# Dealing the shared tasks of a mixture-of-experts layer among its routed tasks, and checking each gather's rows by choice and tile

## The chip, the cores and the metric

The kernel runs on one core of a Trainium2 chip. The time is device microseconds of one execution, and lower is better. TensorE (PE) multiplies matrices, VectorE (DVE) and ScalarE (ACT) work on tiles, GpSimd (POOL) issues the indirect DMAs that scatter and gather rows, and SyncE (SP) and ScalarE issue the plain DMAs. Each engine has its own queue of instructions and works it off in order; the engines meet at semaphores.

## The reference

One transformer layer over 2 batches of 1024 tokens of 256 values, all in float32: causal attention with 16 heads of 128, then a mixture of 32 experts of which each token takes 8, and one shared expert of width 256.

```python
def layer(x):                                   # x: (2, 1024, 256)
    x = x + attention(layernorm(x))             # 16 heads, causal softmax, W_O
    f = layernorm(x)
    idx, w = route(f)                           # sigmoid, bias, best 4 of 8 groups, best 8 experts
    coeff = zeros(T, 32).at[arange(T)[:, None], idx].add(w)
    out = sum over e of coeff[:, e] * ((silu(f @ gate[e].T) * (f @ up[e].T)) @ down[e].T)
    shared = (silu(f @ shared_gate.T) * (f @ shared_up.T)) @ shared_down.T
    return x + out + shared
```

## The kernel before, in words

Attention runs over pairs of heads, batch 0 and then batch 1, and takes the first 1000 us or so. The routing of batch 0 is woven into the pairs of batch 1; that of batch 1 is woven into the first 36 steps of the expert stage.

**Rows by expert.** For each batch, every token row is scattered (L670, POOL) to eight slots of a table in HBM, `xs`, one per chosen expert, sorted by expert. An expert's slots are rounded up to tiles of 128 rows, and an expert without tokens still has one tile. There is room for 96 tiles per batch. The eight choices of a token are ordered by slot, so choice 0 lies early in the table and choice 7 late. Batch 1 has its experts in reversed order.

**Tasks.** The expert stage is a list of 112 tasks, numbered g (`TASKS`, L100). A routed task ("m") takes two tiles of `xs`, 48 tasks per batch. A shared task ("s") takes 128 tokens through the shared expert, 8 per batch. The order is 8 shared tasks of batch 0 (g 0 to 7), 48 routed of batch 0 (8 to 55), 48 routed of batch 1 (56 to 103) and 8 shared of batch 1 (104 to 111). Step n of every engine's list holds A (gate and up products and Silu of task n+2), E (transposes of the rows of task n+4, routed tasks only), B (transpose of the hidden values of task n+1) and C (the down product of task n), as `step_items` writes it (L123). C of a routed task is copied by ScalarE (L1176), and each pair of tasks is stored back to `xs` (L1150). C of a shared task is added by VectorE to the sum `acc` (L1525). The Silu of each task is one ScalarE instruction at L1158.

**Weights.** SyncE loads experts into a ring of 8 slots (L518, L519), 512 KB and 128 KB each. A load waits until the expert that held the slot is done (`until_done`, L521), and the load before must have landed before the next but one is issued: `relay` and `again` (L504, L509) wait for it and tell TensorE through `s_w`. The two halves of the shared expert use ring slots 6 and 7 at the start, and are loaded into the ring once more at the end.

**Gathers and sums.** For every batch, choice k and tile t of 128 tokens, POOL gathers the 128 result rows from `xs` (`gather`, L737; the DMA is L741) into one of 64 landing tiles. Before the eight gathers of one choice, POOL checks that the rows are stored: it loads the largest slot of that choice into a register (L753), works out how many stores that means for each of the four output buffers and waits for them (L756), and counts up `s_need` (L757). Every second gather waits for a task to be done (`behind_task`, L733, a semaphore wait at L735): gather i of both batches, 0 to 127, behind task 47 + i // 2. Every fourth waits until its landing tile was used. VectorE multiplies each gathered tile by its coefficient and adds it to `acc` (`combine`, F items, L1538), for batch 0 two a step from step 62 on. For batch 1 VectorE takes tiles 0 to 4, five products a step from step 103 on, and TensorE sums tiles 5 to 7 with diagonal matrices (D items, `add_gathered`, L1069), three a step from step 104 on. VectorE adds those last three sums (S items, L1609), and SyncE stores the output (L558).

Of the kernel before, what the change touches and what calls it, by code (L numbers as in the profile page):

```python
# [99 lines left out]
TASKS = [("s", 0, NT), ("m", 0, PT), ("m", 1, PT), ("s", 1, NT)]  # L100
TAIL = 36
COMBINE = NT + PT + 6
LAST_ROUTED = NT + B * PT - 1
# [3 lines left out]
YQ, XQ, GATHERS = 4, 4, 64  # L107
# [3 lines left out]
def task(g):  # L111

    for what, b, n in TASKS:
        if g < n:
            return what, b, g
        g -= n


def is_rows(g):
    return NT <= g < NT + B * PT  # L120
# [27 lines left out]
def tail_items():  # L148


    result, late = [], [("F", 1, k * NT + t) for k in range(TOPK) for t in range(BY_DVE)]
    for n in range(TAIL, NTASK):
        if n >= LAST_ROUTED:
            result += late[:BY_DVE]
            del late[:BY_DVE]
        result += step_items(n)
        if n >= COMBINE and 2 * (n - COMBINE) < NT * TOPK:
            result += [("F", 0, 2 * (n - COMBINE)), ("F", 0, 2 * (n - COMBINE) + 1)]
        if n > LAST_ROUTED:
            result += [("D", t, n - LAST_ROUTED - 1) for t in range(BY_DVE, NT)]  # L160
    return result + late + [("S", t, 0) for t in range(BY_DVE, NT)]
# [114 lines left out]
def build(nc, ctx, x, w_a, w_b, w_o, router, bias, experts, out):  # L276
# [3 lines left out]
    def sem(name):  # L280
        return ctx.enter_context(nc.semaphore("s_" + name))
# [37 lines left out]
    number_int = sb("number_int", [1, TILES], mybir.dt.int32)[:, :]  # L319
    number, owner = sb("number", [1, TILES]), sb("owner", [1, TILES])  # L320
    need = [sb(f"need{b}", [1, TOPK], mybir.dt.int32) for b in range(B)]
# [35 lines left out]
    below_ring = sb("below_ring", [P, 12 * D])  # L357
    ring_cols = sb("ring", [P, RING * WC], F32R)
    down_cols = sb("ring_down", [P, RING * D])
    ring_down = [down_cols[:, n * D:(n + 1) * D] for n in range(RING)]  # L360
    ring = [ring_cols[:, n * WC:(n + 1) * WC] for n in range(RING)]
    later = sb("later", [P, 6 * D])
# [5 lines left out]
    yg += [t[:, n * D:(n + 1) * D] for t, count in ((later, 6), (below_ring, 12), (raw_a, 4)) for n in range(count)]  # L368
# [16 lines left out]
    worst_of = [w[0:1, P + 80:P + 80 + TOPK] for w in sheet]  # L385
# [36 lines left out]
    s_y, s_y_out, s_y_add = sem("y"), sem("y_out"), sem("y_add")  # L422
    s_ys = [sem(f"ys{n}") for n in range(YQ)]
# [19 lines left out]

    def y_done(b, t):

        return 2 * NT + b * TILES + t
# [4 lines left out]
    def _(sp):  # L451
# [52 lines left out]
        def relay(idx):  # L504

            sp.wait_ge(s_ring[(idx - 2) % RING], 32 * (idx // RING) + 32)
            sp.sem_inc(s_w, 1)

        def again(place):  # L509

            slot = (-1 - place) % RING
            loads = sum((idx - 2) % RING == slot for idx in range(2 + E))
            sp.wait_ge(s_ring[slot], 32 * (loads + place // RING))
            sp.sem_inc(s_w, 1)  # L514
# [11 lines left out]
        for idx in range(2 + E):  # L526
            if idx == 0:
                sp.wait_ge(s_tables, 1)
            elif idx == 2:
                relay(1)  # L530
                sp.wait_ge(s_pv, PV0 + NP * TRS)
            elif RING <= idx < RING + 2:
                sp.wait_ge(s_y, y_done(0, 0))
            elif idx >= RING + 2:
                until_done(0, idx - 2 - RING)
            load((idx - 2) % RING, E + idx if idx < 2 else idx - 2)
            if idx not in (0, 2):
                relay(idx - 1)
        relay(2 + E - 1)

        for place in range(RING, E):
            if place == RING:
                sp.wait_ge(s_tables, 2)
            until_done(1, E - 1 - (place - RING))
            load((-1 - place) % RING, E - 1 - place)
            if place > RING:
                again(place - 1)
# [4 lines left out]
        again(E + 1)  # L552
# [13 lines left out]
    def _(pool):  # L566
# [166 lines left out]
        def behind_task(g):  # L733

            pool.wait_ge(s_y, 2 * g + 2)  # L735
# [14 lines left out]
        for b in range(B):  # L750
            pool.wait_ge(s_x_free, X_NEED[b])
            for k in range(TOPK):
                quad = pool.value_load(need[b][0:1, k:k + 1], min_val=0, max_val=TILES * P - 1) >> 9  # L753
                for n in range(YQ):
                    stored = ((quad + (YQ - n)) >> 2) + b * PT // 2 // YQ
                    pool.wait_ge(s_ys[n], stored * 16 + YS0)  # L756
                pool.sem_inc(s_need, 1)  # L757
                for t in range(NT):
                    i = b * NT * TOPK + k * NT + t
                    if i >= GATHERS and i % 4 == 0:  # L760
                        pool.wait_ge(s_acc, i - GATHERS + 4)
                    if i % 2 == 0:
                        behind_task(GATHER_FROM + i // 2)
                    gather(b, k * NT + t)

    @block.tensor
    def _(pe):
# [154 lines left out]
        def gate_up(g):  # L922


            what, b, i = task(g)
            if g < 2:

                pe.wait_ge(s_exp, NP * ROWS + EXP0 - 1 + g)
            if what == "s":
                if i == 0:  # L930
                    pe.wait_ge(s_w, 2 if b == 0 else 2 + E + E - RING + 2)
                if i == 0 and b == 1:
                    pe.wait_ge(s_x_free, X_TOKENS)
                weights[g] = ring[RING - 2:] if b == 0 else [ring[RING - 1], ring[RING - 2]]
                downs[g] = ring_down[RING - 2:] if b == 0 else [ring_down[RING - 1], ring_down[RING - 2]]
                at = slice(b * S + i * P, b * S + (i + 1) * P)
                rows = [[(xT_hi[:, d, at], xT_lo[:, d, at]) for d in range(ND)]] * 2
            else:
                if i == 0:
                    pe.wait_ge(s_tables, b + 1)  # L940
                first, second = expert(b, 2 * i), expert(b, 2 * i + 1)
                at = [e & (RING - 1) if b == 0 else (e & (RING - 1)) * -1 + (RING - 1) for e in (first, second)]
                weights[g] = [ring_cols[:, bass.ds(a * WC, WC)] for a in at]
                downs[g] = [down_cols[:, bass.ds(a * D, D)] for a in at]
                pe.wait_ge(s_w, second + (3 if b == 0 else 3 + E - RING))
                pe.wait_ge(s_xs_lo, g - NT + 1)
                cuts = [[slice((j * ND + d) * P, (j * ND + d + 1) * P) for d in range(ND)] for j in range(2)]
                rows = [[(xs_hi[g % 2][:, c], xs_lo[g % 2][:, c]) for c in cut] for cut in cuts]
            for j in range(2):
                hi, lo = [weights[g][j][:, at:at + GU].rearrange("p (m d i) -> p d m i", m=2, d=ND)  # L950
                          for at in (0, GU)]
                to = ps_gu[g % 2][:, j * 2 * I:(j + 1) * 2 * I].rearrange("p (m i) -> p m i", m=2)
                for d in range(ND):
                    last = three(to, *rows[j][d], hi[:, d], lo[:, d], d == 0, d == ND - 1)
            last.then_inc(s_gu, 1)

        def transpose_rows(g):


            _, b, i = task(g)  # L960
            u = g - NT
# [20 lines left out]
        def down(g):  # L982

            what, _, _ = task(g)
            if g == NTASK - 1:
                pe.wait_ge(s_hT_out, g + 1)
            if g == 0:
                pe.wait_ge(s_bank_free, BANK0 + NP * BANKED)
            elif g == 1:
                pe.wait_ge(s_z_lo, NP * 4)  # L990
            else:
                before, b2, i2 = task(g - 2)
                if before == "s":
                    pe.wait_ge(s_y_add, b2 * NT + i2 + 1)
# [7 lines left out]
            if what == "s":  # L1002
                last.then_inc(s_y, 2)
# [75 lines left out]
    def _(act):  # L1079
# [73 lines left out]
        def moe(kind, g):  # L1153
            what, b, i = task(g)
            u = g - NT
# [8 lines left out]
            elif kind == "B":  # L1164
                act.wait_ge(s_hT, g + 1)
                if g >= 2:
                    act.wait_ge(s_y, 2 * g - 2)
                act.activation(hT[g % 2], ps_hT, ACT.Copy).then_inc(s_hT_out, 1)
                if 3 <= u < B * PT and u % 2:
                    store_rows(u // 2 - 1)  # L1170
            elif kind == "C" and what == "m":
                act.wait_ge(s_y, 2 * g + 2)
# [7 lines left out]
            elif kind == "E":  # L1180
                act.wait_ge(s_xT, u + 1)
                act.wait_ge(s_gu, g - 1)
                act.activation(xs_hi[g % 2], ps_xT[u % 2], ACT.Copy).then_inc(s_xs_hi, 1)
# [52 lines left out]
    def _(dve):  # L1236
# [271 lines left out]
        def moe(kind, g):  # L1508
            what, b, i = task(g)
            u = g - NT  # L1510
# [8 lines left out]
            elif kind == "C" and what == "s":  # L1519
                if g == 0:  # L1520
                    dve.wait_ge(s_bank_free, BANK0 + NP * BANKED)
                dve.wait_ge(s_y, 2 * g + 2)
# [3 lines left out]
            elif kind == "E":  # L1526
                dve.wait_ge(s_xs_hi, u + 1)
                dve.tensor_tensor(xs_lo[g % 2], ps_xT[u % 2], xs_hi[g % 2].bitcast(F32),
# [25 lines left out]
        def pair(b, p, order, x_before):  # L1554
            for kind, k, n, m in walk(order):
# [101 lines left out]
```

## Time and profile before

| what | us |
|---|---|
| median of three runs | 1384.3 |
| lowest and highest of the three | 1380.64 and 1385.85 |
| the profiled execution's own time | 1384.66 |
| its span, first to last instruction | 1382.9 |
| TensorE busy | 1319.4 |
| VectorE busy | 910.0 |
| ScalarE busy | 734.4 |
| GpSimd busy | 571.2 |

All rows come from one profiled execution. A time is counted from the start of the span. A busy time sums instructions of one engine; register, branch and semaphore instructions on an engine's queue are not in it. Such instructions appear under the engine's name with a q, as POOLq. In a row of the timeline, square brackets say how long the engine stood idle before it and what ended that.

### The profile page before, as it was taken

The numbers are of one execution on the slowest core, as the hardware profiler recorded it, in microseconds if no ns is written. First come the engines' busy times: TensorE is split into PE (matmuls) and PEld (weight loads), VectorE is DVE, ScalarE is ACT, GpSimd is POOL, SyncE is SP. The second block draws the span as 40 slices with busy tenths as digits, with TensorE's granted clock in tenths as the row PEclk, the third lists the DMA queues.
The fourth block names the chain that finished last, engine by engine and source line by source line (L and its number), as shares of the span: only waits on it lengthen the run. The fifth ranks groups of instructions, "written<-read, shape, count | busy, mean of one in ns | idle before, by whom it ended". The sixth has DMA issues, their size and how long they took to land.

```text
span 1382.9 us, 28575 instructions
## 1 busy us (share of the span) xinstructions
PE 1319.4 (95%) x8578; PEld 1171.3 (85%) x8578; DVE 910.0 (66%) x1875; ACT 734.4 (53%) x1688; POOL 571.2 (41%) x587
## 2 busy tenths in 40 slices
PE   5999999999999899999989999999989998989998
PEld 4888888988889787888778888888878997879996
DVE  5666666666666968677886666666767742346645
ACT  2555555555555555454545555555535664546663
POOL 5535535254330404032135446353000764646575
PEclk9999999999999999999999999999999999999999
DMA  3252645525352000000001111011136999999984
GB/s 120 84 176 87 197 143 172 174 83 195 120 190 95 28 5 28 5 27 20 13 20 66 42 61 62 29 46 57 62 129 197 384 397 340 325 351 383 392 278 124
DMA packets 128822, 197.29 MB, mean 143 GB/s; under 512 B 10464, under 2 KB 100064, under 8 KB 128736
## 3 DMA queue, kind: packets, MB, share of 16 engines
q1 hardware_dynamic: 65328, 111.35, 23.8%
q10 hardware_dynamic: 51120, 51.26, 10.8%
q0 software_dynamic: 12288, 33.57, 6.8%
q8 instruction: 50, 0.82, 0.2%
q14 instruction: 36, 0.29, 0.1%
HBM read 109.10 MB, written 87.03 MB: 142 GB/s over the span
## 4 chain that ended last, share of the span: by engine, by line
PE 85%; DVE 7%; DMA 4%; ACT 2%; issue 1%; SPq 1%; POOL 0%; POOLq 0%; ACTq 0%; DVEq 0%
PE ps_s L773 9%; PE ps_t L832 8%; PE ps_s L775 8%; PE ps_s L774 8%; PE ps_x L773 6%; PE ps_x L774 6%; PE ps_x L775 6%; PE ps_z L773 5%; PE ps_z L775 5%; PE ps_z L774 5%; DMA ring_down<-experts_dram 3%; PE ps_t L998 3%; PE ps_z L998 3%; PE ps_s L967 3%; PE ps_t L773 2%; PE ps_t L774 2%
## 5 line engine op out<-in xcount | busy, mean ns | idle before, releaser
L1108 ACT ACTIVATE prob<-ps_s,neg_max 128x128 f32<-128x128 f32 (+7 forms) x256 | 189.6, 742 | 249.6 <-DVE neg_max L1304 248.4
L1319 DVE TENSOR_TENSOR pT_lo<-ps_t,pT_hi 128x512 fp32r<-128x512 f32 (+2 forms) x320 | 189.6, 603 | 104.9 <-ACT pT_hi L1124 101.3
L1124 ACT ACTIVATE pT_hi<-ps_t 128x512 fp32r<-128x512 f32 (+2 forms) x320 | 161.5, 533 | 95.1 <-PE ps_t L832 94.9
L1304 DVE TENSOR_REDUCE neg_max<-ps_s 128x1 f32<-128x128 f32 (+7 forms) x256 | 186.6, 748 | 8.2 <-PE ps_s L775 6.9
L670 POOL DMA_INDIRECT xs<-xn,slots x128 | 128.6, 1004 | 126.6 <-PE ps_z L998 63.0
L832 PE MATMUL ps_t<-ident,prob 128*128 128x128 f32 x1152 | 170.5, 273 | 7.7 <-DVE pT_lo L1319 3.6
L832 PEld LDWEIGHTS ps_t<-ident,prob 128*128 128x128 f32 x1152 | 136.8, 140 | 30.6 <-DVE pT_lo L1319 5.7
L773 PE MATMUL ps_s<-k_hi,q_hi 128*128 128x512 f32 (+2 forms) x384 | 154.7, 403 | 0.0
L773 PE MATMUL ps_s<-ring,a_hi 128*128 x384 | 126.5, 330 | 15.8 <-SPq L514 8.9
L1516 DVE TENSOR_TENSOR h<-sg,ps_s 128x256 f32<-128x256 f32 x112 | 47.1, 420 | 135.8 <-ACT sg L1158 135.4
L585 POOL TENSOR_TENSOR a_hi<-raw_a,zero 128x512 fp32r<-128x512 f32 x32 | 33.4, 1043 | 243.5 <-PE ps_x L775 158.4
L775 PE MATMUL ps_s<-k_hi,q_lo 128*128 128x512 f32 (+2 forms) x384 | 133.7, 348 | 0.0
L774 PE MATMUL ps_s<-k_lo,q_hi 128*128 128x512 f32 (+2 forms) x384 | 132.7, 346 | 0.0
L773 PE MATMUL ps_z<-pT_hi,v_hi 128*128 128x512 f32 (+2 forms) x320 | 121.8, 381 | 0.5 <-DVE pT_lo L1319 0.5
L775 PE MATMUL ps_z<-pT_hi,v_lo 128*128 128x512 f32 (+2 forms) x320 | 115.5, 361 | 0.0
L774 PE MATMUL ps_z<-pT_lo,v_hi 128*128 128x512 f32 (+2 forms) x320 | 115.4, 361 | 0.0
L774 PE MATMUL ps_s<-ring,a_hi 128*128 x384 | 109.3, 285 | 0.0
L775 PE MATMUL ps_s<-ring,a_lo 128*128 x384 | 109.0, 284 | 0.0
L1158 ACT ACTIVATE sg<-ps_s 128x256 f32<-128x256 f32 x112 | 43.1, 385 | 123.0 <-PE ps_s L775 122.1
L1334 DVE SCALAR_TENSOR_TENSOR acc<-ps_t,inv_sum,acc 128x256 f32<-128x256 f32 x256 | 108.2, 474 | 0.2 <-PE ps_t L775 0.2
L773 PEld LDWEIGHTS ps_s<-ring,a_hi 128*128 128x128 f32 x384 | 73.9, 193 | 21.8 <-issue 19.4
L585 POOL TENSOR_TENSOR o_hi<-raw_o,zero 128x256 fp32r<-128x256 f32 x32 | 20.7, 647 | 167.4 <-PE ps_z L775 166.9
(302 smaller groups left out, 3678.3 us busy)
## 6 DMA issues: line engine op xcount, KB each, us to landing
ring<-ws SPq DMA_DIRECT2D x60, 512.0 KB
xs<-taken SPq DMA_DIRECT2D x16, 1536.0 KB, 9.7
xq<-xs ACTq DMA_DIRECT2D x48, 512.0 KB
xs<-yq ACTq DMA_DIRECT2D x48, 512.0 KB
ws<-split_to SPq DMA_DIRECT2D x34, 512.0 KB, 3.0
raw<-experts_dram SPq DMA_DIRECT2D x34, 256.0 KB, 3.4
raw_a<-w_a_dram SPq DMA_DIRECT2D x15, 512.0 KB, 4.3
ring_down<-experts_dram SPq DMA_DIRECT2D x60, 128.0 KB
```

Of the source, the lines that this page charges most:

```text
L585: pool.tensor_tensor(hi, src, zero[:, 0:1].to_broadcast([P, src.shape[-1]]), ALU.add).then_inc(s_pool, 1)
L670: pool.indirect_dma_start(xs[b], bass.IndirectOffsetOnAxis(ap=slots[b][:, t, k:k + 1], axis=0), xn[:, t, :], None).then_inc(s_xs[b], 16)
L773: pe.matmul(to, w_hi, m_hi, start=start, stop=False, skip_group_check=joins)
L774: pe.matmul(to, w_hi, m_lo, start=False, stop=False, skip_group_check=joins)
L775: return pe.matmul(to, w_lo, m_hi, start=False, stop=stop, skip_group_check=joins)
L832: last = pe.transpose(bank[:, j * P:(j + 1) * P], prob[c][:, j, n * P:(n + 1) * P], ident[:, :])
L998: last = pe.matmul(to, hT[g % 2][:, at], downs[g][j], start=what == "m" or j == 0, stop=what == "m" or j == 1)
L1108: act.activation(prob[c][:, j, 0:width(r)], ps_s[r % 2][:, 0:width(r)], ACT.Exp, bias=neg_max[:, r:r + 1], accum_out=row_sum[:, c, j:j + 1 ...
L1124: act.activation(to, ps_t[m % 2][:, j * P:], ACT.Copy).then_inc(s_hi, 1)
L1304: dve.tensor_reduce(neg_max[:, r:r + 1], ps_s[r % 2][:, 0:width(r)], AX.X, ALU.max, negate=True).then_inc(s_max, 1)
L1319: dve.tensor_tensor(lo, ps_t[m % 2][:, j * P:], hi.bitcast(F32), ALU.subtract).then_inc(s_bank_free, 1)
L1334: last = dve.scalar_tensor_tensor(to, ps_t[m % 2][:, j * D:(j + 1) * D], inv_sum[:, c, q:q + 1], to, ALU.mult, ALU.add)
```

## The change

The list of tasks is dealt anew. Four shared tasks of batch 0 lead. Then come the routed tasks, and behind routed tasks number 20, 28, 36, 44, 52, 60, 68 and 76 of the 96 follows one shared task each, the rest of batch 0's and four of batch 1's. Four shared tasks of batch 1 stay at the end, and each of these steps carries the D items of two choices. Task numbers of the routed tasks now come from the list, and the semaphore of routed tiles (`s_y`) no longer counts shared tasks, which have their own (`s_y_shared`). The shared expert's weights get own tiles, loaded once; the ring serves routed experts alone, and the two loads at the end go. That room comes from landing tiles: 60 instead of 64. The table of needed slots has one entry per choice and tile instead of one per choice, so POOL makes the check of the stored rows before each gather instead of before each eight.

```diff
-TASKS = [("s", 0, NT), ("m", 0, PT), ("m", 1, PT), ("s", 1, NT)]
+LEAD, DEALT_BEHIND = 4, (20, 28, 36, 44, 52, 60, 68, 76)
+NSH = SI // I
-YQ, XQ, GATHERS = 4, 4, 64
+YQ, XQ, GATHERS = 4, 4, 60
+def dealt():
+    shared = [("s", b, i) for b in range(B) for i in range(NT)]
+    result = shared[:LEAD]
+    del shared[:LEAD]
+    for u in range(B * PT):
+        result.append(("m", *divmod(u, PT)))
+        if u in DEALT_BEHIND:
+            result.append(shared.pop(0))
+    return result + shared
+TASKS = dealt()
+LAST_ROUTED = TASKS.index(("m", B - 1, PT - 1))
...
         if n > LAST_ROUTED:
-            result += [("D", t, n - LAST_ROUTED - 1) for t in range(BY_DVE, NT)]
+            result += [("D", t, 2 * (n - LAST_ROUTED - 1) + k) for k in range(2) for t in range(BY_DVE, NT)]
...
-    need = [sb(f"need{b}", [1, TOPK], mybir.dt.int32) for b in range(B)]
+    need = [sb(f"need{b}", [1, NT * TOPK], mybir.dt.int32) for b in range(B)]
...
+    shared_gu = [sb(f"shared_gu{n}", [P, 2 * GU], F32R)[:, :] for n in range(NSH)]
+    shared_down = [sb(f"shared_down{n}", [P, D])[:, :] for n in range(NSH)]
...
+        sp.wait_ge(s_tables, 1)
+        for n in range(NSH):
+            sp.dma_start(shared_gu[n].bitcast(F32), ws[E + n]).then_inc(s_shared, 16)
+            sp.dma_start(shared_down[n], experts[E + n][:, GU:]).then_inc(s_shared, 16)
+        sp.wait_ge(s_pv, PV0 + NP * TRS)
+        for e in range(E):
+            if e >= RING:
+                until_done(0, e - RING)
+            load(e % RING, e)
+            if e > 0:
+                relay(0, e - 1)
...
-        for n in range(2):
-            until_done(1, E - 1 - (E + n - RING))
-            load((-1 - E - n) % RING, E + n)
-            again(E + n - 1)
...
         def behind_task(g):
-            pool.wait_ge(s_y, 2 * g + 2)
+            pool.wait_ge(*done(g))
...
             for k in range(TOPK):
-                quad = pool.value_load(need[b][0:1, k:k + 1], min_val=0, max_val=TILES * P - 1) >> 9
-                for n in range(YQ):
-                    stored = ((quad + (YQ - n)) >> 2) + b * PT // 2 // YQ
-                    pool.wait_ge(s_ys[n], stored * 16 + YS0)
-                pool.sem_inc(s_need, 1)
                 for t in range(NT):
+                    at = t * TOPK + k
+                    quad = pool.value_load(need[b][0:1, at:at + 1], min_val=0, max_val=TILES * P - 1) >> 9
+                    for n in range(YQ):
+                        stored = ((quad + (YQ - n)) >> 2) + b * PT // 2 // YQ
+                        pool.wait_ge(s_ys[n], stored * 16 + YS0)
+                    pool.sem_inc(s_need, 1)
...
-                    step(dve.tensor_reduce(worst_of[k], worst_row[k].rearrange("p (t k) -> p k t", k=TOPK),
-                                           AX.X, ALU.min))
-                    ready()
-                    dve.tensor_scalar(need[k][:, :], worst_of[k], -1.0, BIG,
+                    dve.tensor_scalar(need[k][:, :], worst_row[k], -1.0, BIG,
                                       ALU.mult, ALU.add).then_inc(s_x_free, 1)
```

## Rows read from the trace of the kernel before

**Rows 1.** The page: the span, and the chain that ended last by engine.

```profile
span 1382.9 us, 28575 instructions
...
PE 85%; DVE 7%; DMA 4%; ACT 2%; issue 1%; SPq 1%; POOL 0%; POOLq 0%; ACTq 0%; DVEq 0%
```

**Rows 2.** Waits of TensorE: waiter <- awaited: us in total, times, longest.

```profile
PE ps_s L773 <- SPq L514: 8.9, 3, 4.4
PE ps_s L773 <- SPq L507: 6.5, 3, 4.4
```

**Rows 3.** Windows: stretch, its us, each engine's busy us, PEclk, DMA share, GB/s.

```profile
1010.00:1040.00 30.00, 27.48 (x181) 23.81 (x180) 18.23 (x49) 12.70 (x27) 1.02 (x1) 0.94 0.28 89
1100.00:1150.00 50.00, 50.00 (x378) 48.25 (x377) 24.29 (x43) 31.69 (x69) 34.66 (x35) 1.00 1.06 398
...
1230.00:1240.00 10.00, 5.64 (x27) 5.10 (x26) 2.46 (x6) 2.58 (x7) 1.89 (x2) 0.69 0.98 365
```

**Rows 4.** Timeline of ScalarE, L1158: start, us, instruction, [idle before].

```profile
1153.63 0.39 ACT L1158 ACTIVATE sg<-ps_s 128x256 f32<-128x256 f32 x1 [0.81 <-PE ps_s L775]
1156.56 0.39 ACT L1158 ACTIVATE sg<-ps_s 128x256 f32<-128x256 f32 x1 [0.81 <-PE ps_s L775]
...
1174.04 0.39 ACT L1158 ACTIVATE sg<-ps_s 128x256 f32<-128x256 f32 x1 [1.72 <-PE ps_s L775]
...
1200.45 0.39 ACT L1158 ACTIVATE sg<-ps_s 128x256 f32<-128x256 f32 x1 [0.81 <-PE ps_s L775]
...
1242.49 0.39 ACT L1158 ACTIVATE sg<-ps_s 128x256 f32<-128x256 f32 x1 [0.80 <-PE ps_s L775]
...
1346.99 0.38 ACT L1158 ACTIVATE sg<-ps_s 128x256 f32<-128x256 f32 x1 [0.83 <-PE ps_s L775]
1349.50 0.38 ACT L1158 ACTIVATE sg<-ps_s 128x256 f32<-128x256 f32 x1 [0.83 <-PE ps_s L775]
1353.55 0.38 ACT L1158 ACTIVATE sg<-ps_s 128x256 f32<-128x256 f32 x1 [2.52 <-PE ps_s L775]
```

**Rows 5.** Timeline of POOL: the last scatter, first gathers, the last gather.

```profile
1168.57 0.96 POOL L670 DMA_INDIRECT xs<-xn,slots  x1 [0.30 <-issue]
1175.00 0.99 POOL L741 DMA_INDIRECT yg<-xs,slots  x1 [5.47 <-issue]
...
1177.56 0.95 POOL L741 DMA_INDIRECT yg<-xs,slots  x1 [0.30 <-issue]
...
1375.24 0.95 POOL L741 DMA_INDIRECT xn<-xs,slots  x1 [0.30 <-issue]
```

**Rows 6.** Line L753: count, ns shortest/median/longest, first and last start.

```profile
L753 POOLq TENSOR_LOAD <-need x16: 285/440/1032, 1172.7 to 1358.7; - x16
```

**Rows 7.** Lines L753 and L757 near 1208 and near 1220: two whole checks.

```profile
L753 POOLq TENSOR_LOAD <-need x1: 1032/1032/1032, 1208.1 to 1208.1; - x1
L757 POOLq EVENT_SEMAPHORE  x1: 17/17/17, 1209.9 to 1209.9; - x1
L753 POOLq TENSOR_LOAD <-need x1: 293/293/293, 1220.2 to 1220.2; - x1
L757 POOLq EVENT_SEMAPHORE  x1: 17/17/17, 1221.3 to 1221.3; - x1
```

**Rows 8.** Lines L757, L735 and L753 from 1298 to 1303.

```profile
L757 POOLq EVENT_SEMAPHORE  x1: 17/17/17, 1298.6 to 1298.6; - x1
L735 POOLq EVENT_SEMAPHORE  x2: 17/17/17, 1298.7 to 1300.6; - x2
L753 POOLq TENSOR_LOAD <-need x1: 289/289/289, 1302.6 to 1302.6; - x1
```

**Rows 9.** Timeline of TensorE and VectorE: last sums, and five products.

```profile
1367.06 2.06 DVE L1538 SCALAR_TENSOR_TENSOR acc<-below_ring,ck,acc 128x256 f32<-128x256 f32 x5
1378.10 0.67 PE L1069 MATMUL ps_x<-xn,xq 128*128 128x256 f32 x2 [0.44 <-DMA xn<-xs,slots]
1378.80 0.42 DVE L1609 TENSOR_TENSOR acc<-ps_x,acc 128x256 f32<-128x256 f32 x1 [0.68 <-PE ps_x L1069]
```

More of the change, by code:

```diff
@@ L106, with routed_at @@
 ADDS = NT * TOPK + BY_DVE * TOPK
-YQ, XQ, GATHERS = 4, 4, 64
+YQ, XQ, GATHERS = 4, 4, 60
 SCATTER_FROM, GATHER_FROM = 15, 15 + NT * TOPK // 2
[L111 to L116, printed above, removed]
+def dealt():
[9 more added lines that the diff above has]
+LAST_ROUTED = TASKS.index(("m", B - 1, PT - 1))
 def is_rows(g):
-    return NT <= g < NT + B * PT
+    return g < NTASK and TASKS[g][0] == "m"
+def routed_at(u):
+    return TASKS.index(("m", *divmod(u, PT)))
 def step_items(n):
@@ L361, in build @@
     ring = [ring_cols[:, n * WC:(n + 1) * WC] for n in range(RING)]
-    later = sb("later", [P, 6 * D])
+    later = sb("later", [P, 4 * D])
     with ExitStack() as routing:
@@ L367, in build @@
     yg += [t[:, d, n * D:(n + 1) * D].bitcast(F32) for t in (xT_hi, xT_lo) for d in range(ND) for n in range(S // D)]
-    yg += [t[:, n * D:(n + 1) * D] for t, count in ((later, 6), (below_ring, 12), (raw_a, 4)) for n in range(count)]
+    yg += [t[:, n * D:(n + 1) * D] for t, count in ((later, 4), (above_ring, 4), (raw_a, 4)) for n in range(count)]
     yg += [xn[:, t, :] for t in range(NT)]
@@ L422, in build @@
     s_y, s_y_out, s_y_add = sem("y"), sem("y_out"), sem("y_add")
+    s_y_shared, s_shared = sem("y_shared"), sem("shared")
     s_ys = [sem(f"ys{n}") for n in range(YQ)]
@@ L442, in build, with done @@
     X_TOKENS = X0 + X_LAST + count_of(LAST, ("Y", 2 * NC - 1, ND - 1)) + 1
+    def done(g):
+        what, b, i = TASKS[g]
+        return (s_y, 2 * (b * PT + i) + 2) if what == "m" else (s_y_shared, b * NT + i + 1)
     def y_done(b, t):
-        return 2 * NT + b * TILES + t
+        return b * TILES + t
     block = ctx.enter_context(nc.Block())
@@ L502, in _, with relay @@
         pair(NP - 1, PAIRS - 1, None, 0, False)
[L504 to L513, printed above, removed]
+        def relay(b, place):
+            sp.wait_ge(s_ring[place % RING if b == 0 else (-1 - place) % RING],
+                       32 * (place // RING + (1 if b == 0 else E // RING)))
             sp.sem_inc(s_w, 1)
@@ L524, in until_done @@
             sp.wait_ge(s_y, until + y_done(b, 0))
[L526 to L539, printed above, removed]
+        sp.wait_ge(s_tables, 1)
[9 more added lines that the diff above has]
+                relay(0, e - 1)
+        relay(0, E - 1)
         for place in range(RING, E):
@@ L922, in gate_up @@
         def gate_up(g):
-            what, b, i = task(g)
+            what, b, i = TASKS[g]
             if g < 2:
@@ L929, in gate_up @@
             if what == "s":
-                if i == 0:
-                    pe.wait_ge(s_w, 2 if b == 0 else 2 + E + E - RING + 2)
+                if i == 0 and b == 0:
+                    pe.wait_ge(s_shared, 32 * NSH)
                 if i == 0 and b == 1:
                     pe.wait_ge(s_x_free, X_TOKENS)
-                weights[g] = ring[RING - 2:] if b == 0 else [ring[RING - 1], ring[RING - 2]]
-                downs[g] = ring_down[RING - 2:] if b == 0 else [ring_down[RING - 1], ring_down[RING - 2]]
+                weights[g], downs[g] = shared_gu, shared_down
                 at = slice(b * S + i * P, b * S + (i + 1) * P)
@@ L944, in gate_up @@
                 downs[g] = [down_cols[:, bass.ds(a * D, D)] for a in at]
-                pe.wait_ge(s_w, second + (3 if b == 0 else 3 + E - RING))
-                pe.wait_ge(s_xs_lo, g - NT + 1)
+                pe.wait_ge(s_w, second + (1 if b == 0 else 1 + E - RING))
+                pe.wait_ge(s_xs_lo, b * PT + i + 1)
                 cuts = [[slice((j * ND + d) * P, (j * ND + d + 1) * P) for d in range(ND)] for j in range(2)]
-                rows = [[(xs_hi[g % 2][:, c], xs_lo[g % 2][:, c]) for c in cut] for cut in cuts]
+                rows = [[(xs_hi[i % 2][:, c], xs_lo[i % 2][:, c]) for c in cut] for cut in cuts]
             for j in range(2):
@@ L957, in transpose_rows @@
         def transpose_rows(g):
-            _, b, i = task(g)
-            u = g - NT
+            _, b, i = TASKS[g]
+            u = b * PT + i
             if u % 2 == 0:
@@ L982, in down @@
         def down(g):
-            what, _, _ = task(g)
+            what, _, _ = TASKS[g]
             if g == NTASK - 1:
@@ L991, in down @@
             else:
-                before, b2, i2 = task(g - 2)
+                before, b2, i2 = TASKS[g - 2]
                 if before == "s":
@@ L1002, in down @@
             if what == "s":
-                last.then_inc(s_y, 2)
+                last.then_inc(s_y_shared, 1)
             del weights[g], downs[g]
@@ L1153, in moe @@
         def moe(kind, g):
-            what, b, i = task(g)
-            u = g - NT
+            what, b, i = TASKS[g]
+            u = b * PT + i
             if kind == "A":
@@ L1166, in moe @@
                 if g >= 2:
[L1167 removed]
+                    act.wait_ge(*done(g - 2))
                 act.activation(hT[g % 2], ps_hT, ACT.Copy).then_inc(s_hT_out, 1)
[L1169 to L1170 removed]
+                if g >= 2 and g - 2 != LAST_ROUTED and is_rows(g - 2) and TASKS[g - 2][2] % 2:
+                    store_rows((TASKS[g - 2][1] * PT + TASKS[g - 2][2]) // 2)
             elif kind == "C" and what == "m":
[L1172 removed]
+                act.wait_ge(*done(g))
                 q = u // 2
@@ L1181, in moe @@
                 act.wait_ge(s_xT, u + 1)
-                act.wait_ge(s_gu, g - 1)
-                act.activation(xs_hi[g % 2], ps_xT[u % 2], ACT.Copy).then_inc(s_xs_hi, 1)
+                act.wait_ge(s_gu, 1 if u < 2 else routed_at(u - 2) + 1)
+                act.activation(xs_hi[u % 2], ps_xT[u % 2], ACT.Copy).then_inc(s_xs_hi, 1)
                 for q in rows_due(u):
@@ L1508, in moe @@
         def moe(kind, g):
-            what, b, i = task(g)
-            u = g - NT
+            what, b, i = TASKS[g]
+            u = b * PT + i
             if kind == "A":
```

14 lines of the change are left out of this document (6 added, 8 removed).

## The prediction

> **What bounds the kernel now.** I read the page's span and chain first [rows 1]: 1382.9 us, and 85% of the chain that ended last is TensorE. So a change gains only where TensorE stands still, or loses where it makes TensorE or the last sums wait. Next the waits of TensorE's queue [rows 2]: in the expert stage the named ones go to SyncE's two relays (L507 and L514), that is to expert weights that had not landed. The windows say why [rows 3]: the DMA engines are full (share 1.06, 398 GB/s) while TensorE is full too, and in 1230 to 1240 the DMA share is still 0.98 while TensorE is busy 5.64 us of 10. Last, I followed the one Silu per task (L1158) as a clock of the tasks [rows 4]. The undisturbed pitch is 2.93 us for a routed task (1153.63 to 1156.56) and 2.51 us for a shared one (1346.99 to 1349.50). From 1156.56 to 1174.04, tasks 47 to 50, 17.48 us pass for three pitches: 8.7 us lost. From 1200.45 to 1242.49, tasks 59 to 69, 42.04 us pass for ten pitches: 12.7 us lost. Together 21.4 us is all that a better spread of DMA could return.
>
> There is a second queue that looks harmless now: POOL's. It issues 128 gathers. Undisturbed they start 1.28 us apart (two pitches from 1175.00 to 1177.56), 0.95 us of work and 0.30 us between [rows 5]. The last starts at 1375.24, TensorE takes its row at 1378.10, VectorE's last sum starts at 1378.80 [rows 9], and the span ends at 1382.9. So from the start of the last gather to the end of the span there are 7.7 us. POOL is on the way to the end by this tail alone.
>
> **The change, part by part.**
>
> *Shared tasks dealt among routed ones.* No matmul is added or removed. Four shared tasks run at the head instead of eight, so routed work starts four tasks earlier, at 1010 to 1040, where the DMA share is 0.28 and TensorE is busy 27.48 of 30 us [rows 3]: at most 2.5 us of idle to win or, by the same amount, to lose, as the transposes of rows and their two copies come into the stretch of norms. I take 0. The eight dealt tasks each give the loads 2.51 us [rows 4], but only a task between the one that frees a ring slot and the one that waits for the load helps. By the routing worked out from the reference's inputs (an expert without tokens still has one tile), batch 0 has 85 used tiles of 96 and its expert 15 ends at tile 60, in routed task 29; from there the loads follow each other without a pause, until tasks 40 to 42 of the batch wait. One dealt task, behind routed task 36, lies between: 2.5 us of the 8.7. In batch 1 the loads run from its task 0, and tasks 4 to 13 wait; one dealt task lies behind task 4 and one behind task 12. So for tasks 5 to 12 one dealt task counts and for task 13 two: between 2.5 and 5.0 us of the 12.7 go, and I take 3.6. Sum: 6.1 us, with ends 0 (the loads themselves slow down by as much) and 21.4.
>
> *Weights of the shared experts kept.* Two loads of 640 KB in the head move from ring slots to own tiles, and SyncE's two reloads near 1305 go. Nobody waits for these; on SyncE only output stores are behind them, and those wait for sums. 0 us. Experts 6 and 7 no longer wait for the shared tasks; that is covered by the six already loaded. Four landing tiles fewer (60): a gather i waits for four more sums, which VectorE has made by then. 0 us.
>
> *The end.* Four tasks with six sums each: 2.51 plus twice the 1.54 that three sums add (1349.50 to 1353.55 against 2.51) [rows 4], 5.6 us each, the same work for TensorE as eight with three. VectorE gets five of its 40 products a step (2.06 us for five [rows 9]) in five steps instead of nine: 15 are left behind the last task, 6.2 us, before the last three sums. Set against TensorE's own remaining sums that lengthens the end by an estimated 3.4 us, if nothing else is late.
>
> *One check of the rows needed per gather instead of one per eight.* This is the costly part. The check is a load of a register (L753), arithmetic, four waits and an increment (L756, L757), all on POOL's queue, and all gathers stand behind it. It ran 16 times; it will run 128 times. The register load takes 285/440/1032 ns [rows 6], 0.55 us in the mean of the 16. From the start of the load to the increment the shortest and one of the longest unblocked checks took 1.1 us (1220.2 to 1221.3, load 0.29) and 1.8 us (1208.1 to 1209.9, load 1.03) [rows 7]: the load plus 0.82 us. About 0.09 us later the next instruction starts. Issuing a gather holds the queue as well: after the check at 1298.6, the queue's wait (L735) that opens gather 72 is at 1298.7, the one that opens gather 76 at 1300.6, and the load behind gather 79 starts at 1302.6 [rows 8]. Four gathers take 1.95 us of the queue each time, 0.49 us each, while the gathers run 1.28 us apart. Now eight issues and one check are 5.4 us for 10.2 us of gathers: hidden. Afterwards each gather needs 0.55 + 0.82 + 0.09 + 0.49 = 1.95 us of the queue, more than the 1.28 us that cover it.
>
> The Trainium skill's page "Perfetto Trace Analysis", section "Sequencer Loop", says that a sequencer reads one instruction after the other, pushes engine instructions into a queue, where they wait, and executes control instructions itself. The order of [rows 8] agrees with it.
> So 128 gathers end when POOL's queue lets them. The start: the last scatter was at 1168.57 and the first gather at 1175.00 [rows 5]; the scatter hangs on task 46, which comes earlier by part of the first loss. I take 1173.3, between 1171.5 (all of what goes before it) and 1177 (head late). The last gather starts 127 x 1.95 = 247.7 us later, at 1421.0; plus 7.7 us the span is 1428.7, and with the 1.8 us by which the profiled execution's time (1384.66) exceeds its span, 1430. That time is 0.4 us above the median of the three runs, which I neglect. No other wait reaches so far: rows needed are stored long before (the last real tile is in task 43 of batch 1), TensorE is through with its tasks near 1375, and VectorE asks for batch 0's last gather in step 93, 36 pitches and some 6 us of loss behind 1200.45, near 1312, while that gather starts at 1173.3 + 63 x 1.95 = 1296. The 6 us from the loads and the 3 us of the end vanish behind the gathers.
> Ends for the pitch: if every load is short, 0.29 + 1.40 = 1.69 us, time 1397; if every load takes a second, 2.43 us, 1491. The mean lies nearer the middle, since the 16 loads split about evenly.
>
> **Rivals.**
> 1. *The checks hide.* If issuing is cheap or overlaps the next check, a gather needs little more of the queue than its check and the pitch stays 1.3 to 1.5. Then 6.1 us go from the loads and 3.4 come at the end: 1384.7 - 6.1 + 3.4 = 1382. For it: checks in [rows 7] ran beside gathers. Against it: the regular 1.95 us for four in [rows 8]. It decides for a pitch below about 1.55 us: 127 x 1.55 from 1173.3 end at 1370, where the tasks end. Not slower; chance 0.10, of which 0.09 within the bound. The Trainium skill's page "Perfetto Trace Analysis", section "DMA Instruction — SWDGE (GPSIMD)", speaks for this rival: there the sequencer is free for the next instruction after decode and push, while the semaphore wait and the descriptors come later elsewhere.
> 2. *The loads get all their time back* and the checks hide: 1384.7 - 21.4 + 3.4 = 1367. Against it: only two or three dealt tasks lie in the right places, and DMA stays full. Chance 0.04.
> 3. *The change doesn't do what it says:* the finer check lets no gather start earlier, since POOL is late anyway. That is inside the forecast.
>
> **How the numbers follow.** Forecast, POOL's queue as the bound: 0.86, at 1430. Its range goes from the short loads with an early start, 1394, to a pitch of 2.2 us, 1466; about 0.07 of its chance lies outside, with the rivals some 0.2. A measurement of this kernel can tell about 0.5% (7 us) from no change. Faster 0.05, same 0.09, slower 0.86.
>
> **What would show it.** In the profile afterwards: 128 loads on L753; gathers 1.7 to 2.2 us apart with the idle between them put to issue, from about 1173 to past 1400; the last Silu near 1370, then long idle gaps of TensorE before L1069 that a gather's DMA ends; smaller gaps at tasks 47 to 50 and none of 6 us at tasks 68 and 69. If the gathers are 1.3 us apart, the price of a check or of an issue is wrong; if they start late, the scatters are; if TensorE stands still elsewhere, it is the head.

## The result, and the profile after

The changed kernel takes 1417.0 us (median of 8 runs, 1415.85 to 1423.07) against 1381.81 us for the kernel before (1380.31 to 1386.02): 1.0256 times as long, with a 95% interval of 1.0237 to 1.0276. The prediction was 1430, between 1394 and 1466. The profiled execution took 1418.55 us, 1.75 us more than its span.

The page of the changed kernel, the span and the chain that ended last by engine, answers to [rows 1]:

```profile
span 1416.8 us, 29429 instructions
...
PE 84%; DVE 6%; issue 3%; DMA 2%; POOLq 2%; ACT 2%; POOL 1%; SPq 0%; ACTq 0%; DVEq 0%
```

POOL's queue was at 0% of the chain and is now at 2%; "issue" went from 1% to 3%. The chain in order of time shows what these are. Its columns are start, us, and what held the chain; this is a stretch behind the last routed task:

```profile
1365.08 0.56 issue
1365.63 0.29 POOLq L763
1366.89 0.53 issue
1367.41 0.29 POOLq L763
...
1408.69 0.55 issue
1409.46 2.72 DMA yg<-xs,slots
1412.32 1.21 PE ps_x L1077 x2
1413.55 0.42 DVE acc L1614
```

A register load (L763, which was L753), the rest of the check, the issue of a gather, and again; then the last gather's data, TensorE's last sum and VectorE's. Followed back, this chain leaves POOL's queue for TensorE at 1345.66, behind a store of rows (`xs<-yq`). The check there did not wait for that store: from the end of its load to its increment it took 0.87 us, and the 128 checks took between 0.83 and 1.19 us each. So no check was held up by stored rows, and the queue ran at its own pace from the first gather on, long before the chain shows it. The line's group, as in [rows 6], and one whole check near 1305, as in [rows 7]:

```profile
L763 POOLq TENSOR_LOAD <-need x128: 283/290/1250, 1171.7 to 1407.5; - x128
...
L763 POOLq TENSOR_LOAD <-need x1: 290/290/290, 1304.8 to 1304.8; - x1
L763 POOLq FUSED_REGOPS  x1: 158/158/158, 1305.1 to 1305.1; - x1
...
L766 POOLq FUSED_REGOPS  x4: 82/86/148, 1305.3 to 1305.8; - x4
L767 POOLq EVENT_SEMAPHORE  x1: 17/17/17, 1305.9 to 1305.9; - x1
```

128 loads, and a check of 1.1 us even where its load is short. POOL's timeline, the first three gathers and the last two, answers to [rows 5]:

```profile
1174.29 0.99 POOL L749 DMA_INDIRECT yg<-xs,slots  x1 [4.07 <-PE ps_t L1006]
1176.00 0.96 POOL L749 DMA_INDIRECT yg<-xs,slots  x1 [0.72 <-issue]
1177.69 0.95 POOL L749 DMA_INDIRECT yg<-xs,slots  x1 [0.73 <-issue]
...
1407.76 0.94 POOL L749 DMA_INDIRECT yg<-xs,slots  x1 [0.78 <-issue]
1409.46 0.94 POOL L749 DMA_INDIRECT yg<-xs,slots  x1 [0.76 <-issue]
```

A gather still takes 0.95 us of the engine, but the gap behind it has grown from 0.30 us to between 0.72 and 0.79 us in 72 of 127 cases, and it is longer in 45. Of the 112 us of these gaps the profile puts 63 to "issue" (the engine waits for its own queue) and 31 to stores, which the lengths of the checks above rule out. From the first start to the last there are 235.17 us for 127 pitches, 1.852 us each; [rows 5] had 1.28 for an undisturbed pair of gathers.

TensorE meets this at the end. Its waits (waiter <- awaited: us in total, times, longest) and two windows, in the columns of [rows 3]:

```profile
PE ps_s L1077 <- DMA yg<-xs,slots: 10.2, 2, 9.7
PE ps_s L1077 <- DMA raw_a<-xs,slots: 10.0, 2, 9.2
PE ps_s L1077 <- DMA xn<-xs,slots: 9.5, 2, 8.8
PE ps_s L782 <- SPq L529: 8.5, 3, 3.6
...
1230.00:1240.00 10.00, 10.00 (x78) 9.69 (x77) 5.82 (x15) 5.72 (x13) 6.02 (x6) 1.00 1.05 379
...
1360.00:1410.00 50.00, 15.34 (x37) 7.90 (x35) 10.45 (x25) 4.32 (x13) 26.57 (x28) 0.59 0.29 84
```

The gathers now hold TensorE up three times by 9 us, at L1077 (which was L1069), and from 1360 to 1410 it is busy for 15.34 us of 50. Of the waits for weights one line is left (L529, 8.5 us in three waits), where [rows 2] had two, of 8.9 and 6.5 us; the window 1230 to 1240, a hole of 4.36 us in [rows 3], is full.

ScalarE's Silu (L1166, which was L1158), the clock of the tasks of [rows 4], shows what the new order did. Around the two remaining stalls, and at the last task:

```profile
1152.18 0.39 ACT L1166 ACTIVATE sg<-ps_s 128x256 f32<-128x256 f32 x1 [1.65 <-PE ps_s L784]
1157.06 0.39 ACT L1166 ACTIVATE sg<-ps_s 128x256 f32<-128x256 f32 x1 [2.75 <-PE ps_s L784]
1164.78 0.39 ACT L1166 ACTIVATE sg<-ps_s 128x256 f32<-128x256 f32 x1 [5.61 <-PE ps_s L784]
1169.38 0.38 ACT L1166 ACTIVATE sg<-ps_s 128x256 f32<-128x256 f32 x1 [1.02 <-PE ps_s L784]
...
1198.47 0.38 ACT L1166 ACTIVATE sg<-ps_s 128x256 f32<-128x256 f32 x1 [0.83 <-PE ps_s L784]
1206.04 0.39 ACT L1166 ACTIVATE sg<-ps_s 128x256 f32<-128x256 f32 x1 [5.89 <-PE ps_s L784]
1210.49 0.39 ACT L1166 ACTIVATE sg<-ps_s 128x256 f32<-128x256 f32 x1 [0.87 <-PE ps_s L784]
...
1357.46 0.39 ACT L1166 ACTIVATE sg<-ps_s 128x256 f32<-128x256 f32 x1 [2.93 <-PE ps_s L784]
```

The undisturbed pitch is 2.95 to 2.96 us here. Tasks 47 to 49 take 17.20 us and lose 8.3; tasks 60 and 61 take 12.02 and lose 6.1. Together 14.4 us, where the kernel before lost 21.4 [rows 4]: 7.0 us came back in this pair of executions, and the order did what it was dealt for. In the profiled executions of the later kernels with these places, apart from the one with double checks, between about 11.5 and 15 us stayed lost, so some 6 to 10 us come back. Almost none of it reaches the end here: the first gather starts 0.7 us earlier than in [rows 5], and from there on the pitch of the gathers decides.

### The profile page after: what moved, and what is told of

Read it like the earlier page. It is cut to its first block, busy times and chain, and to the rows that moved or that the text cites. A ratio compares the mean times of both kernels' runs of the same rounds, so it can differ in the third digit from the quotient of the medians.

```text
span 1416.8 us, 29429 instructions
## 1 busy us (share of the span) xinstructions
PE 1328.2 (94%) x8578; PEld 1175.7 (83%) x8578; DVE 908.2 (64%) x1873; ACT 734.8 (52%) x1688; POOL 572.1 (40%) x587
## 4 chain that ended last, share of the span: by engine, by line
PE 84%; DVE 6%; issue 3%; DMA 2%; POOLq 2%; ACT 2%; POOL 1%; SPq 0%; ACTq 0%; DVEq 0%
PE ps_s L782 9%; PE ps_t L841 8%; PE ps_s L784 8%; PE ps_s L783 8%; PE ps_x L782 6%; PE ps_x L784 6%; PE ps_x L783 6%; PE ps_z L782 5%; PE ps_z L783 5%; PE ps_z L784 5%; PE ps_t L1006 3%; PE ps_z L1006 3%; PE ps_s L975 3%; PE ps_t L782 2%; PE ps_t L783 2%
## 5 line engine op out<-in xcount | busy, mean ns | idle before, releaser
L1166 ACT ACTIVATE sg<-ps_s 128x256 f32<-128x256 f32 x112 | 43.1, 385 | 113.5 <-PE ps_s L784 113.5
L782 PEld LDWEIGHTS ps_s<-ring,a_hi 128*128 128x128 f32 x384 | 74.2, 193 | 12.7 <-issue 10.2
```

Of the source, the lines that this page charges most:

```text
L782: pe.matmul(to, w_hi, m_hi, start=start, stop=False, skip_group_check=joins)
```

## The experiments

The theory: the 128 checks on POOL's queue set the end, and nothing else does. Rival A: the new order costs the time, since gathers and sums are pushed towards the end. Rival B: what a check waits for (stored rows) costs the time, not its instructions.

**One part alone, from either side.** The first kernel keeps the new order and goes back to 16 checks (and, not shown, to a list of needs with one entry per choice):

```diff
             for k in range(TOPK):
+                quad = pool.value_load(need[b][0:1, k:k + 1], min_val=0, max_val=TILES * P - 1) >> 9
+                for n in range(YQ):
...
+                pool.sem_inc(s_need, 1)
                 for t in range(NT):
-                    at = t * TOPK + k
-                    quad = pool.value_load(need[b][0:1, at:at + 1], min_val=0, max_val=TILES * P - 1) >> 9
-                    for n in range(YQ):
...
-                    pool.sem_inc(s_need, 1)
```

> The changed kernel, but with POOL's check of the rows needed made once per choice again (16 checks for 128 gathers); the order of the tasks stays the new one. Theory (POOL's queue is filled by 128 checks, and that alone sets the end): gathers start 1.28 us apart again, the 42 us by which the tail follows the tasks go, and what is left is the order: the last Silu near 1357.5 as in the changed kernel, 15 products left to VectorE at the end; span 1382.9 - 4.6 + 3.4 = 1381.7, time 1383.5, between 1377 and 1388. Rival A (the new order costs the time, because gathers and sums are pushed to the end): 1417, at least 1405.

Measured: 1380.05 us, 0.9974 of the kernel before (0.9959 to 0.9990). The first and the last gather of its POOL timeline, and the one that followed its last long wait:

```profile
1171.36 0.99 POOL L750 DMA_INDIRECT yg<-xs,slots  x1 [3.99 <-DMA xs<-yq]
...
1318.81 0.95 POOL L750 DMA_INDIRECT xT_hi<-xs,slots  x1 [6.87 <-DMA xs<-yq]
1320.06 0.94 POOL L750 DMA_INDIRECT xT_hi<-xs,slots  x1 [0.31 <-issue]
...
1369.51 0.95 POOL L750 DMA_INDIRECT yg<-xs,slots  x1 [0.30 <-issue]
```

The gap is back at 0.30 us, and the 37 us between the changed kernel and this one are gone; the time is 3.5 us below the expected 1383.5. The end looks different from what had been thought, too: gather 88 waits for stored rows (xs<-yq) until 1318.81, then 39 pitches of 1.30 us follow with no gap over 0.31 us, and the span ends 7.3 us behind the last start.

The second kernel is the kernel before, its order unchanged, with one check per gather (the same loop as in the change; a small tile shares its room with another, as in the change, to make space for the longer list).

> The kernel before, with its old order of tasks, but with one check per gather. Theory (the checks alone): first gather at 1175.0, then 127 pitches of 1.85 us as in the changed kernel, last gather at 1410, plus 7.7 to the end of the span and 1.8 beside it: 1419.5, between 1410 and 1428. Rival A (the order costs the time): 1384, at most 1390.

Measured: 1419.96 us, 1.0250 (1.0221 to 1.0278), 0.5 us from the expected time. That closeness is partly luck: in the profiled execution (1422.18 us) the last gather starts 2.8 us later than the expected 1410, at the changed kernel's gap:

```profile
1412.80 0.94 POOL L741 DMA_INDIRECT xn<-xs,slots  x1 [0.77 <-issue]
```

So the check alone makes the kernel before as slow as the whole change, and the change without the check is no slower than the kernel before. Rival A falls.

**The number of checks.** One check per two gathers (the list of needs holds the later one of each pair):

```diff
                 for t in range(NT):
-                    at = t * TOPK + k
+                    if t % 2 == 0:
+                        at = t // 2 * TOPK + k
...
```

> The changed kernel with one check per two gathers (the later need of the two). Theory (queue time): one check of 1.25 us and two issues of 0.57 us are 2.39 us for two gathers, under the 2.56 us that two take, so the queue is hidden again: pitch 1.28 to 1.35 and a time within 5 us of the kernel with one check per choice, 1378 to 1390. Rival B (not the instructions of a check cost the time, but what it waits for, stored rows, so that half of the checks leave about half of the loss): 1395 to 1405.

Measured: 1380.76 us, 0.9974 (0.9957 to 0.9991). This is the kernel with 16 checks again, although it makes 64. Half of the checks cost nothing, the whole costs 36 us: a threshold, as queue time makes one, and no proportion, as Rival B had it. Two of its gathers at full pace, and one behind a wait for rows:

```profile
1308.32 0.94 POOL L751 DMA_INDIRECT yg<-xs,slots  x1 [7.16 <-DMA xs<-yq]
1309.57 0.94 POOL L751 DMA_INDIRECT yg<-xs,slots  x1 [0.30 <-issue]
...
1324.71 0.94 POOL L751 DMA_INDIRECT xT_hi<-xs,slots  x1 [6.37 <-DMA xs<-yq]
```

They start 1.25 us apart. The finer check moves the wait for a late row by two gathers only: with 16 checks gather 88 waits for it, until 1318.81, and gather 90 follows 2.5 us later; here gathers 88 and 89 go ahead, at 1316.14 and 1317.40, and gather 90 waits until 1324.71. The two waits end with a store of the same buffer, which landed at 1317.54 there and at 1323.51 here, since the tasks of this execution ran some 6 us later (last Silu at 1358.92 against 1352.96). Behind its store gather 90 starts 2.5 us earlier with 64 checks, and no gain in the time is seen: 1380.76 against 1380.05 us. The gathers stand in one queue, and whichever needs a late row stops those behind it.

Each check made twice:

```diff
                     pool.sem_inc(s_need, 1)
+                    at = t * TOPK + k
+                    quad = pool.value_load(need[b][0:1, at:at + 1], min_val=0, max_val=TILES * P - 1) >> 9
+                    for n in range(YQ):
...
+                    pool.sem_inc(s_need, 1)
```

> The changed kernel with each check made twice, the same load, waits and increment again, so the second never waits for anything. Theory (the price is the check's own instructions): each gather is 1.25 us later, pitch 3.10, last gather at 1174.3 + 127 x 3.10 = 1568, time 1577, between 1545 and 1610. Rival B (the price is waiting for stored rows): 1417, at most 1430.

Measured, one run: 1576.49 us, 0.5 from the expected time. Its timeline of POOL:

```profile
1173.82 0.99 POOL L749 DMA_INDIRECT yg<-xs,slots  x1 [5.27 <-issue]
...
1567.40 0.95 POOL L749 DMA_INDIRECT yg<-xs,slots  x1 [1.98 <-issue]
```

127 pitches in 393.58 us, 3.099 each: the second check, which has nothing to wait for, costs 3.099 - 1.852 = 1.247 us. Then the first costs as much, and 0.605 us of the 1.852 are the gather's issue and what other waits there are. The changed kernel's own trace agrees: from a check's increment to the next load its queue takes 0.55 to 0.65 us in all but two cases. Rival B falls.

**Which part of a check.** One kernel loads the register once per choice and keeps the four waits with every gather:

```diff
             for k in range(TOPK):
+                quad = pool.value_load(need[b][0:1, k:k + 1], min_val=0, max_val=TILES * P - 1) >> 9
                 for t in range(NT):
-                    at = t * TOPK + k
-                    quad = pool.value_load(need[b][0:1, at:at + 1], min_val=0, max_val=TILES * P - 1) >> 9
                     for n in range(YQ):
...
```

The other does the reverse: to the kernel with 16 checks it adds a load per gather, whose value is not used.

```diff
                 for t in range(NT):
+                    pool.value_load(need[b][0:1, k:k + 1], min_val=0, max_val=TILES * P - 1)
...
```

> The changed kernel with the register loaded once per choice, while the four waits, their arithmetic and the increment stay with every gather. Theory (only the sum on the queue counts): 0.57 us of issue and 0.68 of arithmetic, waits and increment are 1.25 us a gather, no more than POOL's engine needs (1.26): pitch 1.25 to 1.32 where nothing else is awaited, time 1378 to 1388. Rival E (four waits per gather are the price, the load is not): at least 1405.

> The changed kernel with the four waits once per choice, while a register load (of a value that is not used) with its range check stays with every gather. Theory (only the sum on the queue counts): 0.57 us of issue and 0.39 + 0.27 of load, arithmetic and range check are 1.23 us a gather, hidden as well: 1378 to 1388. Rival F (the register load by itself holds up the engine): at least 1400.

Measured, one run each: 1384.37 and 1381.99 us. Either half hides behind the gathers; only both together pass 1.25 us. Neither half is bad by itself, and Rivals E and F fall.

**Where the shared tasks lie.** With 16 checks the order counts again, so its step can be tried:

```diff
-LEAD, DEALT_BEHIND = 4, (20, 28, 36, 44, 52, 60, 68, 76)
+LEAD, DEALT_BEHIND = 4, (30, 33, 36, 39, 50, 51, 54, 58)
```

> The changed kernel with one check per choice (as in the run with 16 checks) and the eight dealt tasks moved to behind routed tasks 30, 33, 36, 39, 50, 51, 54 and 58, that is between the task that frees a ring slot and the task that waits for the load. In the run with 16 checks TensorE still lost about 7.2 us at tasks 47 to 49 and 4.3 at tasks 60 and 61. Theory (a dealt task covers 2.5 us of a stall only where it lies between freeing and waiting; and the last gathers start when the rows of the late routed tasks are stored, so they come earlier with the tasks): three more dealt tasks ahead of the first stall and two more ahead of the second cover 11 of these 11.5 us, the whole tail comes earlier with them: 1369, between 1364 and 1375. Rival C (DMA is full there, so that what the dealt tasks cover comes back as later loads and new stalls): at least 1377.

Measured: 1371.9 us, 0.9920 of the kernel before (0.9904 to 0.9937), which beats both kernels. TensorE's wait for weights in the two kernels with 16 checks, first with the places of the change, then with the new ones:

```profile
PE ps_s L782 <- SPq L530: 8.5, 4, 3.4
```

```profile
PE ps_s L782 <- SPq L530: 2.1, 3, 1.4
```

And the last Silu and the last gather with the new places:

```profile
1344.99 0.38 ACT L1166 ACTIVATE sg<-ps_s 128x256 f32<-128x256 f32 x1 [2.92 <-PE ps_s L784]
...
1361.07 0.95 POOL L750 DMA_INDIRECT yg<-xs,slots  x1 [0.30 <-issue]
```

The last Silu comes 8.0 us earlier than with the places of the change (1352.96), the last gather 8.4 (1369.51), the time 8.2 (7.5 by the two ratios to the kernel before). Rival C falls: the loads did not take the covered time back. Of the 11 us that were expected 8 came; 1.2 us stay lost at tasks 49 and 50, 0.6 at 62, and 1.6 turn up at task 73.

The same places with the check per gather:

> The same eight places, but with the changed kernel's check per gather. Theory (POOL's queue alone sets the end, whatever the tasks do): first gather between 1167 and 1174 and 127 pitches of 1.85 us: 1410 to 1418, so within 7 us of the changed kernel although its tasks end some 11 us earlier. Rival A (the tasks' end counts): about 1406.

Measured, one run: 1411.73 us, inside the range, 5 us under the changed kernel and 6 above Rival A's. The tasks end 13.9 us earlier than there, so those 5 us need a reason:

```profile
1165.33 0.99 POOL L749 DMA_INDIRECT yg<-xs,slots  x1 [4.29 <-issue]
...
1402.65 0.94 POOL L749 DMA_INDIRECT yg<-xs,slots  x1 [0.76 <-issue]
...
1343.54 0.38 ACT L1166 ACTIVATE sg<-ps_s 128x256 f32<-128x256 f32 x1 [2.93 <-PE ps_s L784]
```

The first gather starts 9.0 us earlier than in the changed kernel, at 1165.33, which is before the 1167 that had been allowed for, since the scatters ahead of it hang on earlier tasks; 127 pitches are 2.2 us longer in sum (1.869 each); 6.8 us remain at the last gather and in the span (1410.0 against 1416.8). With a check per gather it is the start of the gathers that counts, not the end of the tasks, and Rival A falls here by the trace more than by the time.

**The products left for the end.** The prediction charged 3.4 us for 15 products that VectorE has left behind the last task. One kernel with 16 checks gives VectorE eight a step, so none is left:

```diff
-            result += late[:BY_DVE]
-            del late[:BY_DVE]
+            result += late[:8]
+            del late[:8]
```

> The run with 16 checks, with one change: VectorE gets eight of its 40 products a step instead of five, so that none is left behind the last task. Theory (after the last task the end hangs on the stream of gathers, 39 of them at 1.25 to 1.3 us behind the wait for stored rows near 1319): no change against the run with 16 checks, 0.9974 of the kernel before, 1380, and the last gather again starts some 7.3 us before the end of the span. Rival D (the 15 products left to VectorE lengthen the end by 3.4 us, as the prediction had it): 0.995 of the kernel before, 1376.6, with the last gather earlier or nearer to the end.

Measured: 1382.38 us, 0.9996 (0.9985 to 1.0008): nothing gained. Against the kernel with 16 checks it is 2 us longer, but the intervals of the two ratios overlap. Its last gather, and one of VectorE's last products:

```profile
1373.62 0.95 POOL L750 DMA_INDIRECT yg<-xs,slots  x1 [0.31 <-issue]
...
1373.14 0.48 DVE L1546 SCALAR_TENSOR_TENSOR acc<-yg,ck,acc 128x256 f32<-128x256 f32 x1 [0.70 <-DMA yg<-xs,slots]
```

The products wait for gathers now instead of standing in a heap, and the span again ends 7.4 us behind the last gather. Rival D falls: the heap lay beside the gathers. Of the 4.2 us between the two profiled executions, gather 88 accounts for 2.0, as it starts at 1320.79 instead of 1318.81. The 39 pitches behind it account for 2.1, at 52.8 us instead of 50.7: three of these gathers hold the engine for 1.67 to 2.07 us each. Why they do is not shown.

## Why the prediction held, and which of its steps missed

**The mechanism** is the forecast one: the queue of POOL, one check per gather. Both kernels that isolate it came within 0.5 us of times worked out from the changed kernel's pitch and its parts, for the old order partly by luck, as said there. The Trainium skill's page "Perfetto Trace Analysis", section "Sequencer Loop", says that a sequencer takes instructions one by one, pushes an engine's work into a queue and runs control instructions itself. By that rule a check's instructions add up with every issue, and the trace agrees: 3.099, 1.852 and 1.25 us with two, one and half a check per gather, the last held by the engine.

**The price of a check and an issue** was set at 1.95 us and is 1.852. The term that was mis-sized is the register load: the mean of 16 loads, 0.55 us, where 128 have a median of 290 ns (the row above) and a mean of 0.39 us. The 93 loads that start before 1345, while the tasks run, average 0.43 us; none of the 35 behind them takes over 0.37. The other 1.40 us measured 1.46. That is 127 x 0.10 = 12.4 us of the 13 between forecast and result.

**The start and the tail.** The first gather started at 1174.29 (1173.3 forecast), and the span ended 7.3 us behind the start of the last (7.7 forecast). With the measured pitch the forecast's sum is 1174.3 + 235.2 + 7.3 + 1.75 = 1418.55, the profiled time.

**The order.** 6.1 us of stalls were to go, and 7.0 went, but the sum is near by luck, as the split was wrong: the first stall kept 8.3 of its 8.7 us where 2.5 were to go, the second lost 6.6 of 12.7 where 3.6 were to go. That a dealt task helps only between freeing and waiting is borne out by the kernel with the places moved. That all of it vanishes behind the gathers was right.

**The end.** The last Silu was put near 1370 and came at 1357.46, since TensorE's sums in the last steps, which the forecast counted ahead of it, follow it and wait for gathers. The estimate of 3.4 us for VectorE's heap missed: the stream of gathers covers it. Rival 1's 1382 for hidden checks is thus near the 1380.05 of the kernel with 16 checks by luck: one term of its sum is wrong, and what ends that kernel, a late row and 39 gathers behind it, is not in the sum.

**Rivals.** The first lost because issue and check do not overlap on the queue. The Trainium skill's page "Perfetto Trace Analysis", section "DMA Instruction — SWDGE (GPSIMD)", shows the sequencer free after decode and push. Decode and push are no small thing here, as 0.52 to 0.58 us of "issue" lie ahead of each load in the chain above. The second, 1367, could not show with the checks in the way; with 16 checks and better places 1371.9 was reached. The third, that the finer check lets no gather start earlier since POOL is late anyway, holds with 128 checks, none of which waited. With 64, where POOL is not late, two gathers went ahead of the late row, and no gain in time is seen.

## What to carry to other kernels

Count the instructions of a queue that feeds a slow engine: a check that is free when made once per eight transfers can be free at once per two and set the end of the kernel at once per one, because only what exceeds the engine's own pitch is paid, and then on every transfer. A finer wait at the head of one queue gains little if the next item's need stops all behind it, so ask first how often the coarse wait is what holds. Work dealt out to cover a stall covers it only between the event that starts the load and the task that waits for it; read those two places before choosing where it goes.

## What had not been expected of the hardware

A register load from the on-chip list takes between 283 and 305 ns in 96 of 128 cases and up to 1250 ns in the others, so the mean of 16 was a poor guide, and the median of so few (440) too.

From 1360 to 1410, where TensorE stood still for up to 9.7 us at a time, its granted clock was 0.59 in the mean, most of it at the lower of its two levels (1.2 and 2.4 GHz). The last task's four matmuls (L1006), behind such a pause at 1383.91, took 1.91 us, against 1.03 at 1352.15, so that pauses near the end make the work that is left there dearer:

```profile
1352.15 1.03 PE L1006 MATMUL ps_t<-shared_down,hT 128*128 128x256 f32 x4
...
1383.91 1.91 PE L1006 MATMUL ps_z<-shared_down,hT 128*128 128x256 f32 x4
```

The same holds behind the two stalls for weights. From 1161.2 to 1168.0 and from 1202.2 to 1208.9, at the end of waits of some 3 us and behind them, the granted clock was 0.50 (the lower level), and TensorE was busy for 12.0 us of these 13.5; the four matmuls of a down product took 1.91 us at 1165.81 against 1.03 at 1157.51. At the full clock that work would take about half, an estimate from these rows, so of the 14.4 us lost some 8.5 are waits and some 6 the lower clock behind them.

The pitch of an undisturbed routed task was 2.93 us in the profiled execution before and 2.96 in the one after. Matmuls of the same form between 1255 and 1355, min/median/max ns: before, after, and the old order with a check per gather:

```profile
L773 PE MATMUL ps_s<-ring,a_hi x120: 277/280/470, 1255.3 to 1341.4; 128*128 x120
```

```profile
L782 PE MATMUL ps_s<-ring,a_hi x116: 278/283/472, 1255.5 to 1344.1; 128*128 x116
```

```profile
L774 PE MATMUL ps_s<-ring,a_hi x120: 278/283/470, 1255.5 to 1342.1; 128*128 x120
```

The old order has the longer form too, so the new order alone is not its cause. The new order with 16 checks has a median of 282 ns, so the check per gather alone is not either. What is stays open; over 96 tasks it is under 3 us.
